# Attention beside a gated feed-forward: value matmuls of eight chunks together, ten probability buffers, last products in the buffer of the sums

## The chip, the cores and the metric

The kernel runs on the 8 cores of one Trainium2 chip. Each core does the same program on its own half of one of four sequences. The time is device microseconds of the slowest core. The kernel before takes 3196.95 us (median of 3 runs, 3195.98 to 3197.18).

## The reference

One layer, batch 4, 4096 positions, width 1024, everything in float32:

```python
def attn(x):                       # 16 heads of 64
    qk = x @ Wqk + bqk ; v = x @ Wv + bv
    s = q @ k.T / sqrt(64), causal mask
    return softmax(s) @ v
x = x + attn(layernorm(x))
h = silu(n @ w1.T * s1) * (n @ w2.T * s2)     # n = layernorm(x), 1024 -> 4096
h = gelu(h @ h1.T * sh1) ; h = gelu(h @ h2.T * sh2)    # 4096 -> 4096
x = x + h @ w3.T * s3                         # 4096 -> 1024
```

## The kernel before

A core holds the keys and values of all 4096 positions of its sequence and every second tile of 128 queries, 2048 in all, in four groups g = 0 to 3 of 512 queries. A head pair hp (0 to 7) of a group goes over E = 8g + 8 chunks of 128 keys (8, 16, 24, 32), the last eight of them masked. For one chunk, `scores` (L385) makes two matmuls of 64 rows, one per head, that lie side by side in the array; ScalarE makes the exponentials of both heads in one instruction (L842) into one of NP = 6 buffers of `ptb`; VectorE multiplies the masked chunks by the mask (L652) and adds each chunk to the running sums `sacc` (L657, L659); `av` (L398) makes two value matmuls of 64 columns that accumulate in the PSUM bank `pav` over all chunks of the pair.

There are two parts. In the first (0 to 428 us of the profiled core), eight blocks of 512 positions are normalised and projected to K, Q and V (L488, L496, L503), and the attention of group 0 runs in between, one chunk a step. In the second, four feed-forward blocks b = 0 to 3 of 512 rows run one after the other: the gated pair w1, w2 (L538), the two square layers h1 and h2 (L559: 64 outputs of 32 matmuls each, into `pf[0]` and `pf[1]` in turn), and w3 (L581). Attention of group b + 1 is laid into h1 and h2 of block b, two chunks a step: after the matmuls ic = 7 and ic = 23 of an output, PE takes as many steps as `steps_at` (L186) gives. That is 67 steps for group 1, 99 for group 2 and 128 for group 3, on 128 places. Of the tail after the last step (values, denominators, transposes) that of group 3 falls into w3.

The order on every engine is written out by hand, by the same generators (`attention` in pe, dve and act). Within a step PE does the scores of chunks c and c + 1, and on every second step, where c is a multiple of 4, the value matmuls of the four chunks before c (at c = 0 the last four of the pair before). In this text such a bunch is called a lump: 8 matmuls. Scores of chunk m wait for the exponential of chunk m - 2 (L391), since there are two score buffers (in group 0 one, L389). The exponential of chunk m waits for the value matmuls and the sum of chunk m - NP (`earlier`, L178). ScalarE does the exponentials of the steps of an output and then the Gelu of that output (L904); between the two functions it loads its table.

The functions on VectorE that read `pav` (L666, `take_values`) and the products of w3 (`y_out`, L713) are the other ones that the change comes near. `y_out` multiplies a w3 result into one of two buffers `ytmp` of their own (L716) and adds it to the rows (L720). On the queue of POOL the values of pair n are loaded (L318) once the last value matmul of pair n - 2 is done. During L894 and L895 two of the `ptb` buffers serve as scratch, and buffers 0 to 3 hold the normalised rows.

```python
for c in range(0, E, k):
    ...
    if c % 4 == 0:
        for j in range(4):
            if c > 0:
                av(g, hp, c - 4 + j)
            elif hp > 0:
                av(g, hp - 1, E - 4 + j)
    yield
```

Of the kernel before, what the change touches and what calls it, by code (L numbers as in the profile page):

```python
# [7 lines left out]
F32 = mybir.dt.float32  # L8
BF16 = mybir.dt.bfloat16
AF = mybir.ActivationFunctionType  # L10
ALU = mybir.AluOpType
# [4 lines left out]
NGRP = 4  # L16
EPS = 1e-5
NU = 88
NP = 6
NT = 24  # L20


def _build(exact):
# [22 lines left out]
    sb = lambda name, shape, dt: es.enter_context(nc.sbuf_tensor(name, shape, dt))  # L46
# [6 lines left out]
    s3b = sb("s3b_t", [128, D], F32)  # L53
# [13 lines left out]
    qb = sb("qb", [128, 8, 512], BF16)  # L67
    ptb = sb("ptb", [128, NP, 1024], BF16)
    xn2_fm = sb("xn2_fm", [128, 8, 512], BF16)
    sacc = sb("sacc", [128, 2, 512], F32)  # L70
# [2 lines left out]
    rz = sb("rz", [128, 8], F32)  # L73
    ao = sb("ao", [128, 512], F32)
    at = sb("at", [128, 512], F32)
    ytmp = [sb(f"ytmp{i}", [128, 512], F32) for i in range(2)]


    es_a = ExitStack()
# [51 lines left out]
    acc3 = [pf[0][:], pf[1][:], psc[1][:, 0:512], psc[1][:, 512:1024]]  # L131
# [21 lines left out]
    s_mm3, s_yt, s_y = sem("s_mm3"), sem("s_yt"), sem("s_y")  # L153
# [3 lines left out]
    E_of = lambda g: 8 * g + 8  # L157
    pair_n = lambda g, hp: g * 8 + hp
# [16 lines left out]
    def sc_buf(m):  # L175
        return psc[0] if m <= group_end(0) else psc[(m - 1) % 2]

    def earlier(g, hp, c, k):  # L178

        if c >= k:  # L180
            return g, hp, c - k
        n = pair_n(g, hp) - 1
        return (n // 8, n % 8, E_of(n // 8) - k + c) if n >= 0 else None

    def steps_at(g, slot):

# [166 lines left out]
    def pe(tensor):  # L353
# [31 lines left out]
        def scores(g, hp, c):  # L385
            n, m, aw = pair_n(g, hp), chunk_n(g, hp, c), aw_of(g, c)
            if g == 0:
                if m > 1:
                    tensor.wait_ge(s_exp, m - 1)  # L389
            else:  # L390
                tensor.wait_ge(s_exp, m - 2)  # L391
            for rt in (0, 64):
                ins = tensor.matmul(sc_buf(m)[:, rt * 8 + aw:rt * 8 + 512],  # L393
                                    keys(n)[rt:rt + 64, c * 128:(c + 1) * 128], qb[rt:rt + 64, hp, aw:512],
                                    start=True, stop=True)
            ins.then_inc(s_sc, 1)

        def av(g, hp, c):  # L398
            n, m, aw = pair_n(g, hp), chunk_n(g, hp, c), aw_of(g, c)
            if c == 0:  # L400
                if g == 0:
                    tensor.wait_ge(s_v0[n % 2], 16 * (n // 2 + 1))
                else:
                    tensor.wait_ge(s_vld[n % 2], 16 * (n // 2 - 3))
                if n > 0:
                    tensor.wait_ge(s_ao, n)
            tensor.wait_ge(s_exp, m)
            if c >= 8 * g:
                tensor.wait_ge(s_msk, n * 8 + c - 8 * g + 1)
            for pi in range(2):  # L410
                ins = tensor.matmul(pav[pi * 64:(pi + 1) * 64, aw:512],  # L411
                                    values(n)[:, c * 128 + pi * 64:c * 128 + (pi + 1) * 64],
                                    ptb[:, (m - 1) % NP, pi * 512 + aw:(pi + 1) * 512],
                                    start=(c == 0), stop=(c == E_of(g) - 1), skip_group_check=True)
            ins.then_inc(s_av, 1)

        def denominators(n):
            tensor.wait_ge(s_hl, n + 1)
            if n > 0:
                tensor.wait_ge(s_x2, n)  # L420
            for t in range(4):
                for pi in range(2):
                    for part, first in ((s_hi, True), (s_lo, False)):
                        ins = tensor.matmul(pz[:, 2 * t + pi:2 * t + pi + 1], part[:, pi, t * 128:(t + 1) * 128],
                                            ones[:, 0:1], start=first, stop=not first)
            ins.then_inc(s_zb, 1)

        def out_transposes(n):
            tensor.wait_ge(s_ao, n + 1)
            tensor.wait_ge(s_rz, n + 1)  # L430
            for t in range(4):
                ins = tensor.transpose(pz[:, t * 128:(t + 1) * 128], ao[:, t * 128:(t + 1) * 128], identf[:])
            ins.then_inc(s_aot, 1)

        def attention(g, k):

            E = E_of(g)
            if g == 0:
                tensor.wait_ge(s_q0, 16)
            else:  # L440
                tensor.wait_ge(s_qld, 16 * g)
                tensor.wait_ge(s_ev12, 32 * g)
            for hp in range(8):
                n = pair_n(g, hp)
                if g == 0:
                    tensor.wait_ge(s_k0[n % 2], 16 * (n // 2 + 1))
                else:
                    tensor.wait_ge(s_kld[n % 2], 16 * (n // 2 - 3))
                for c in range(0, E, k):
                    if c == 6 and hp > 0:  # L450
                        out_transposes(n - 1)
                    for j in range(k):
                        scores(g, hp, c + j)
                    if c == 2 and hp > 0:
                        denominators(n - 1)
                    if c % 4 == 0:
                        for j in range(4):
                            if c > 0:
                                av(g, hp, c - 4 + j)
                            elif hp > 0:  # L460
                                av(g, hp - 1, E - 4 + j)
                    yield
            for j in range(4):
                av(g, 7, E - 4 + j)
            yield
            denominators(pair_n(g, 7))
            yield
            out_transposes(pair_n(g, 7))
            yield

        tensor.wait_ge(s_id, 16)
        for t in range(4):
            if t >= 2:
                tensor.wait_ge(s_xf, tr_n(0, t - 2))
            ln_transposes(0, t, xn_tm, pt[t % 2])
        tensor.wait_ge(s_ini, 1)
        more = attention(0, 1)
        for a in range(NBLK):
            xn = xn_fm[a % 2]
            tensor.wait_ge(s_xf, tr_n(a, 3))  # L480
            for r in range(NT):
                bank_free(a, r)
                dst = pk[r % 3]
# [14 lines left out]
                else:  # L498
                    t, half = (r - 16) // 2, r % 2
# [15 lines left out]

        for b in range(NGRP):
            more = attention(b + 1, 2) if b + 1 < NGRP else iter(())

            def attend(k):
# [44 lines left out]
            for u8 in range(8):  # L564
                half, icg = u8 // 4, u8 % 4
# [27 lines left out]
    def dve(vector):  # L593
# [51 lines left out]
        def chunk(g, hp, c):  # L645

            n, m, aw = pair_n(g, hp), chunk_n(g, hp, c), aw_of(g, c)
            p_ = halves(ptb[:, (m - 1) % NP, :])
            vector.wait_ge(s_exp, m)
# [6 lines left out]
            if c == 1:  # L656
                vector.tensor_tensor(sacc[:], halves(ptb[:, (m - 2) % NP, :]), p_, ALU.add).then_inc(s_sac, 1)  # L657
            elif c > 1:
# [52 lines left out]
        def y_out(b, half):  # L711
            xb = xr[b % 2]
            for t in range(4):  # L713
                n = b * 8 + half * 4 + t
                vector.wait_ge(s_mm3, mm3_n(b, half * 4 + 3, t))
                vector.tensor_tensor(ytmp[t % 2][:], acc3[t], s3b[:, half * 512:(half + 1) * 512], ALU.mult  # L716
                                     ).then_inc(s_yt, 1)
                vector.wait_ge(s_yt, n + 1)
                dst = xb[:, t, half * 512:(half + 1) * 512]
                vector.tensor_tensor(dst, ytmp[t % 2][:], dst, ALU.add).then_inc(s_y, 1)  # L720

        vector.memset(rec4[1][:], 1.0).then_inc(s_warm, 1)
        vector.memset(ones[:], 1.0)
# [16 lines left out]
        for a in range(NBLK):  # L740
            i = a + 1
            for r in range(NT):
# [19 lines left out]
                if r >= 16:  # L762
                    t, half = (r - 16) // 2, r % 2
# [49 lines left out]
    def act(scalar):  # L813
# [14 lines left out]
        def attention(g, k):  # L828
            E = E_of(g)
            if g < 2:  # L830
                scalar.wait_ge(s_mbp, g + 1)
            for hp in range(8):
                n = pair_n(g, hp)
                for c0 in range(0, E, k):
                    for c in range(c0, c0 + k):
                        m, aw = chunk_n(g, hp, c), aw_of(g, c)
                        scalar.wait_ge(s_sc, m)
                        old = earlier(g, hp, c, NP)
                        if old:
                            scalar.wait_ge(s_av, chunk_n(*old))  # L840
                            scalar.wait_ge(s_sac, sac_n(*old))
                        scalar.activation(halves(ptb[:, (m - 1) % NP, :])[:, :, aw:512],  # L842
                                          halves(sc_buf(m)[:])[:, :, aw:512],
                                          AF.Exp, scale=0.125, bias=mbp[:, n:n + 1]).then_inc(s_exp, 1)
                    yield
# [127 lines left out]
```

## Time and profile before

| | |
|---|---|
| median of 3 runs | 3196.95 us |
| the profiled execution | 3195.41 us |
| its span, slowest core (core 6) | 3193.8 us |
| spans of the 8 cores | 3183.8 to 3193.8 us |
| PE busy | 3112.1 us (97%) |
| ScalarE busy | 1574.0 us (49%) |
| VectorE busy | 1109.0 us (35%) |
| value matmuls | 1280, in 160 lumps of 8: 16, 32, 48 and 64 in groups 0 to 3 |

The table is to be read with the order above: the shares of ScalarE and VectorE are means over parts in which they do very different amounts. The span is 1.6 us shorter than the time of the same execution, and that execution is 1.5 us below the median.

### The profile page before, as it was taken

What the parts mean: (1) busy time and instruction counts of PE and PEld (TensorE: products, weight loads), DVE (VectorE), ACT (ScalarE), POOL (GpSimd) and SP (SyncE); (2) the same over time, 40 slices, a digit from 0 to 9 for tenths busy, and PEclk for the clock granted to TensorE, in tenths of its full rate; (3) what the DMA queues carried; (4) which work ended last, traced back from release to release, by engine and by line L of the source; (5) the groups of instructions that cost most, each with busy time, mean ns of one, the idle gap of its engine ahead of it and who ended that gap; (6) DMA issues with size and microseconds to landing.
All of it is one profiled execution on the core that took longest, in us unless ns stands there. A gap on an engine that the chain in (4) does not pass through costs nothing.

```text
span 3193.8 us, 45145 instructions; the slowest of 8 cores (3183.8 to 3193.8 us)
## 1 busy us (share of the span) xinstructions
PE 3112.1 (97%) x16201; PEld 1389.9 (44%) x16514; DVE 1109.0 (35%) x1596; ACT 1574.0 (49%) x1741; POOL 174.5 (5%) x222
## 2 busy tenths in 40 slices
PE   6999999999999999999999999999999999999999
PEld 3544444444444444444444444444444444444444
DVE  2466721333333213444444313555555510000001
ACT  2445434666666136677776136777777523010100
POOL 2333310000000000000000000000000000000000
PEclk9999999999999999999999999999999999999999
DMA  9533164444444553444444553444433354444444
GB/s 185 174 99 111 63 218 150 144 141 158 147 145 164 184 188 133 143 160 144 146 139 145 202 187 128 143 146 152 158 139 119 124 176 148 158 146 157 149 154 145
DMA packets 83044, 480.26 MB, mean 150 GB/s; under 512 B 8592, under 2 KB 14992, under 8 KB 35216
## 3 DMA queue, kind: packets, MB, share of 16 engines
q1 hardware_dynamic: 60528, 396.62, 36.9%
q0 software_dynamic: 22304, 80.75, 8.2%
q8 instruction: 141, 2.31, 0.3%
q14 instruction: 71, 0.58, 0.1%
HBM read 454.27 MB, written 29.36 MB: 151 GB/s over the span
## 4 chain that ended last, share of the span: by engine, by line
PE 94%; DMA 2%; issue 1%; DVE 1%; ACT 1%; DVEq 0%; POOL 0%; ACTq 0%; SPq 0%; POOLq 0%
PE pf L559 55%; PE psc L538 13%; PE psc L393 5%; PE pav L411 4%; PE pf L581 3%; PE psc L581 3%; PE pf L503 2%; DMA wv_bf<-wv 2%; PE pf L488 1%; PE pk L503 1%; PE pf L496 1%; PE pn L366 1%; PE pk L488 1%; PE pk L496 1%; DMA wring<-wall 0%
## 5 line engine op out<-in xcount | busy, mean ns | idle before, releaser
L559 PE MATMUL pf<-bbuf,wring 128*128 128x512 bf16 x3987 | 900.0, 379 | 7.8 <-issue 2.9
L559 PE MATMUL pf<-abuf,wring 128*128 128x512 bf16 x3991 | 899.4, 379 | 8.0 <-issue 3.3
L659 DVE TENSOR_TENSOR sacc<-sacc,ptb 128x1024 f32<-128x1024 f32 (+3 forms) x576 | 605.1, 1051 | 411.5 <-ACT ptb L842 372.0
L842 ACT ACTIVATE ptb<-psc,mbp 128x1024 bf16<-128x1024 f32 (+3 forms) x640 | 599.6, 983 | 207.8 <-PE psc L393 199.6
L559 PEld LDWEIGHTS pf<-abuf,wring 128*128 128x128 bf16 x4096 | 388.8, 98 | 495.6 <-issue 44.4
L559 PEld LDWEIGHTS pf<-bbuf,wring 128*128 128x128 bf16 x4096 | 388.7, 98 | 493.2 <-issue 42.2
L538 PE MATMUL psc<-xn_fm,wring 128*128 128x512 bf16 x2008 | 440.7, 379 | 5.2 <-DMA wring<-wall 1.9
L842 ACT ACT_TABLE_LOAD x194 | 248.9, 1283 | 164.4 <-PE psc L393 161.0
L904 ACT ACT_TABLE_LOAD x190 | 243.8, 1283 | 155.0 <-PE pf L559 152.7
L538 PEld LDWEIGHTS psc<-xn_fm,wring 128*128 128x128 bf16 x2048 | 200.2, 98 | 244.9 <-issue 3.9
L894 ACT ACTIVATE ptb<-psc,c_s 128x512 bf16<-128x512 f32 x128 | 88.0, 687 | 268.5 <-PE psc L538 268.4
L652 DVE TENSOR_TENSOR ptb<-ptb,maskt 128x256 bf16<-128x256 bf16 x256 | 79.9, 312 | 349.2 <-ACT ptb L842 348.8
L716 DVE TENSOR_TENSOR ytmp<-pf,s3b_t 128x512 f32<-128x512 f32 x16 | 11.1, 691 | 543.6 <-PE pf L581 543.6
L904 ACT ACTIVATE abuf<-pf,c_sh 128x512 bf16<-128x512 f32 x128 | 88.0, 687 | 218.5 <-PE pf L559 217.4
L793 DVE TENSOR_TENSOR abuf<-ptb 128x512 bf16<-128x512 bf16 x128 | 54.5, 425 | 392.5 <-ACT ptb L895 385.5
L393 PE MATMUL psc<-qb,kb 64*128 64x512 bf16 (+3 forms) x1280 | 180.7, 350 | 7.0 <-ACT ptb L842 6.9
L904 ACT ACTIVATE bbuf<-pf,c_sh 128x512 bf16<-128x512 f32 x128 | 88.0, 687 | 192.7 <-PE pf L559 191.5
L411 PE MATMUL pav<-ptb,vb 128*64 128x512 bf16 (+3 forms) x1280 | 150.3, 355 | 2.0 <-DVE ptb L652 1.8
L581 PE MATMUL pf<-wring,abuf 128*128 128x512 bf16 x501 | 115.0, 379 | 0.6
L581 PE MATMUL psc<-wring,abuf 128*128 128x512 bf16 x501 | 115.0, 379 | 0.6
L393 PEld LDWEIGHTS psc<-qb,kb 64*128 64x128 bf16 x1280 | 40.6, 94 | 145.7 <-issue 144.6
L411 PEld LDWEIGHTS pav<-ptb,vb 128*64 128x64 bf16 x1280 | 60.0, 109 | 87.1 <-issue 59.9
(92 smaller groups left out, 1538.7 us busy)
## 6 DMA issues: line engine op xcount, KB each, us to landing
wring<-wall SPq DMA_DIRECT2D x352, 1024.0 KB, 5.7
xr<-x_kv SPq DMA_DIRECT2D x8, 2048.0 KB, 10.8
k_sp<-kst POOLq DMA_DIRECT2D x8, 1024.0 KB, 5.2
v_sp<-vst POOLq DMA_DIRECT2D x8, 1024.0 KB, 5.4
kb<-k_sp POOLq DMA_DIRECT2D x8, 1024.0 KB, 6.1
vb<-v_sp POOLq DMA_DIRECT2D x8, 1024.0 KB, 7.0
xr<-x_kv POOLq DMA_DIRECT2D x3, 2048.0 KB, 13.1
kb<-k_sp POOLq DMA_DIRECT2D x8, 768.0 KB, 5.5
```

The lines of the kernel that those rows point to most:

```text
L393: ins = tensor.matmul(sc_buf(m)[:, rt * 8 + aw:rt * 8 + 512], keys(n)[rt:rt + 64, c * 128:(c + 1) * 128], qb[rt:rt + 64, hp, aw:512], star ...
L411: ins = tensor.matmul(pav[pi * 64:(pi + 1) * 64, aw:512], values(n)[:, c * 128 + pi * 64:c * 128 + (pi + 1) * 64], ptb[:, (m - 1) % NP, pi ...
L488: ins = tensor.matmul(dst[:], wqk_bf[:, ic, 1024 + r * 128:1152 + r * 128], xn[:, ic, :], start=(ic == 0), stop=(ic == 7))
L503: ins = tensor.matmul(dst[:], xn[:, ic, t * 128:(t + 1) * 128], wv_bf[:, ic, half * 512:(half + 1) * 512], start=(ic == 0), stop=(ic == 7))
L538: ins = tensor.matmul(w12_bank(oc, s_), wt[:, oc % 2, s_, ic, :], xn2_fm[:, ic, :], start=(ic == 0), stop=(ic == 7))
L559: ins = tensor.matmul(pf[oc % 2][:], wt[:, ic, :], src[:, ic, :], start=(ic == 0), stop=(ic == 31))
L581: ins = tensor.matmul(acc3[t], abuf[:, ic, t * 128:(t + 1) * 128], wt[:, j, :], start=(ic == 0), stop=(ic == 31))
L652: vector.tensor_tensor(p_[:, :, aw:aw + 128], p_[:, :, aw:aw + 128], maskt[:, rel % 2:rel % 2 + 1, :].to_broadcast([128, 2, 128]), ALU.mul ...
L659: vector.tensor_tensor(sacc[:, :, aw:512], sacc[:, :, aw:512], p_[:, :, aw:512], ALU.add).then_inc(s_sac, 1)
L842: scalar.activation(halves(ptb[:, (m - 1) % NP, :])[:, :, aw:512], halves(sc_buf(m)[:])[:, :, aw:512], AF.Exp, scale=0.125, bias=mbp[:, n: ...
L894: scalar.activation(su[oc % 2], w12_bank(oc, 0), AF.Silu, scale=scc["s1"][:, oc:oc + 1])
L904: scalar.activation(dst[:, oc, :], pf[oc % 2][:], AF.Gelu, scale=scale[:, oc:oc + 1]).then_inc(s_evh, 1)
```

## The change

A lump is now of eight chunks, 16 matmuls, at steps where c is a multiple of 8: every fourth step in groups 1 to 3, and once a pair in group 0. To keep the exponentials of eight chunks and two more, `ptb` has ten buffers. The room for them comes in part from `ytmp`, which is now the two halves of `sacc`. `earlier` is rewritten, since ten chunks back from a pair of eight chunks can be two pairs back. All else is as it was.

```diff
-NP = 6
+NP = 10
+LUMP = 8
...
-    ytmp = [sb(f"ytmp{i}", [128, 512], F32) for i in range(2)]
+    ytmp = [sacc[:, i, :] for i in range(2)]
...
     def earlier(g, hp, c, k):
 
-        if c >= k:
-            return g, hp, c - k
-        n = pair_n(g, hp) - 1
-        return (n // 8, n % 8, E_of(n // 8) - k + c) if n >= 0 else None
+        n, c = pair_n(g, hp), c - k
+        while c < 0:
+            n -= 1
+            if n < 0:
+                return None
+            c += E_of(n // 8)
+        return n // 8, n % 8, c
...
-                    if c % 4 == 0:
-                        for j in range(4):
+                    if c % LUMP == 0:
+                        for j in range(LUMP):
                             if c > 0:
-                                av(g, hp, c - 4 + j)
+                                av(g, hp, c - LUMP + j)
                             elif hp > 0:
-                                av(g, hp - 1, E - 4 + j)
+                                av(g, hp - 1, E - LUMP + j)
                     yield
-            for j in range(4):
-                av(g, 7, E - 4 + j)
+            for j in range(LUMP):
+                av(g, 7, E - LUMP + j)
...
-                vector.tensor_tensor(ytmp[t % 2][:], acc3[t], s3b[:, half * 512:(half + 1) * 512], ALU.mult
+                vector.tensor_tensor(ytmp[t % 2], acc3[t], s3b[:, half * 512:(half + 1) * 512], ALU.mult
```

## Rows read from the trace of the kernel before

**Rows 1.** The page: its head, and the chain that ended last, by engine

```profile
span 3193.8 us, 45145 instructions; the slowest of 8 cores (3183.8 to 3193.8 us)
PE 94%; DMA 2%; issue 1%; DVE 1%; ACT 1%; DVEq 0%; POOL 0%; ACTq 0%; SPq 0%; POOLq 0%
```

**Rows 2.** Windows: length, busy us (instructions) by engine, clock, DMA share, GB/s

```profile
140.00:428.00 288.00, 265.49 (x1722) 138.54 (x1747) 187.96 (x334) 135.19 (x188) 91.68 (x101) 0.96 0.32 105
538.00:1050.00 512.00, 508.13 (x2671) 221.12 (x2722) 170.22 (x232) 320.01 (x319) 9.00 (x17) 1.00 0.46 154
1219.00:1770.00 551.00, 544.59 (x2924) 230.12 (x2979) 247.72 (x297) 389.12 (x383) 9.02 (x17) 1.00 0.44 148
1938.00:2522.00 584.00, 579.62 (x3148) 234.49 (x3210) 323.24 (x354) 458.33 (x448) 6.38 (x12) 1.00 0.40 138
```

**Rows 3.** Waits of PE from 532 to 2573 us: us in total, times, longest

```profile
PE psc L393 <- ACT ptb L842: 0.9, 2, 0.6
```

**Rows 4.** Timeline of PE from 2036 us, group 3: start, us, what, count

```profile
2041.17 0.61 PE L393 MATMUL psc<-qb,kb 64*128 64x512 bf16 x4
2041.71 1.05 PE L411 MATMUL pav<-ptb,vb 128*64 128x512 bf16 x8
2042.69 3.63 PE L559 MATMUL pf<-abuf,wring 128*128 128x512 bf16 x16
2046.25 0.61 PE L393 MATMUL psc<-qb,kb 64*128 64x512 bf16 x4
2046.79 3.63 PE L559 MATMUL pf<-abuf,wring 128*128 128x512 bf16 x15
```

**Rows 5.** Timeline of ScalarE, same stretch

```profile
2041.81 1.28 ACT L842 ACT_TABLE_LOAD   x1
2043.11 2.12 ACT L842 ACTIVATE ptb<-psc,mbp 128x1024 bf16<-128x1024 f32 x2
```

**Rows 6.** Timeline of all engines from 1308 us, group 2, pair 1, chunks 12 and 14

```profile
1326.12 0.61 PE L393 MATMUL psc<-qb,kb 64*128 64x512 bf16 x4
1329.34 2.12 ACT L842 ACTIVATE ptb<-psc,mbp 128x1024 bf16<-128x1024 f32 x2
1331.20 0.79 PE L393 MATMUL psc<-qb,kb 64*128 64x512 bf16 x4
```

**Rows 7.** Timeline of all engines from 1436 us, group 2, pair 3, chunks 4 and 6

```profile
1437.59 0.61 PE L393 MATMUL psc<-qb,kb 64*128 64x512 bf16 x4
1440.41 2.12 ACT L842 ACTIVATE ptb<-psc,mbp 128x1024 bf16<-128x1024 f32 x2
1443.11 0.61 PE L393 MATMUL psc<-qb,kb 64*128 64x512 bf16 x4
```

**Rows 8.** Timeline of all engines from 1966 us, group 3, pair 0, chunks 12 and 14

```profile
1970.33 2.12 ACT L842 ACTIVATE ptb<-psc,mbp 128x1024 bf16<-128x1024 f32 x2
1973.26 0.61 PE L393 MATMUL psc<-qb,kb 64*128 64x512 bf16 x4
```

**Rows 9.** Timeline of PE in the projections, around two lumps of group 0

```profile
187.94 1.71 PE L411 MATMUL pav<-ptb,vb 128*64 128x512 bf16 x8 [0.20 <-issue]
348.47 0.29 PE L393 MATMUL psc<-qb,kb 64*128 64x128 bf16 x2 [3.46 <-ACT ptb L842]
359.01 0.52 PE L411 MATMUL pav<-ptb,vb 128*64 128x256 bf16 x8
```

**Rows 10.** Waits of VectorE from 532 to 2573 us

```profile
DVE ao L666 <- PE pav L411: 22.1, 17, 2.5
```

**Rows 11.** Timeline of all engines at the end of group 3: normalised rows, transposes

```profile
2542.26 4.64 ACT L821 ACTIVATE ptb<-xr,nb,rstd 128x1024 bf16<-128x1024 f32 x4 [0.36 <-DVE nb L610]
2565.40 1.06 PE L357 MATMUL pt<-identb,ptb 128*128 128x128 bf16 x16
```

**Rows 12.** DMA issues: size, median us to landing

```profile
vb<-v_sp POOLq DMA_DIRECT2D x8, 1024.0 KB, 7.0
```

More of the change, by code:

```diff
@@ L719, in y_out @@
                 dst = xb[:, t, half * 512:(half + 1) * 512]
-                vector.tensor_tensor(dst, ytmp[t % 2][:], dst, ALU.add).then_inc(s_y, 1)
+                vector.tensor_tensor(dst, ytmp[t % 2], dst, ALU.add).then_inc(s_y, 1)
         vector.memset(rec4[1][:], 1.0).then_inc(s_warm, 1)
```

## The prediction, made before the changed kernel ran

> **What bounds the kernel now.** I read the page first. The chain that ended last is 94% PE [rows 1], so the question is not which engine is busy but how closely PE's instructions follow each other. The windows by stage say where that holds. In the three stretches of h1 and h2 that carry attention PE is busy for 508 of 512 us, 545 of 551 and 580 of 584 us, at full clock; in the projections for 265 of 288, at a clock of 0.96 [rows 2]. ScalarE is at 62%, 71% and 78% in the three stretches, so it gets nearer from group to group (320 of 512, 389 of 551, 458 of 584). PE's waits over all of that, 532 to 2573 us, come to 0.9 us for exponentials [rows 3]. So in the second part PE sets the time, with instructions at their own pace, and only what a PE instruction itself costs can be won there. In the projections PE has stalls of several us that others end [rows 9].
>
> **What a lump costs.** The timeline of PE in group 3 shows it in one step [rows 4]. Sixteen L559 matmuls last 3.63 us, of which the last is 0.38 (the mean duration of such a matmul is 379 ns on the page); fifteen starts take 3.25 us, 0.217 us from start to start. Four scores begin at 2041.17 and the lump at 2041.71; the lump begins at 2041.71 and L559 goes on at 2042.69, 0.98 us later. Its four chunks (two matmuls side by side) would take 4 x 0.217 = 0.87 us at that pace. The lump's own row, 1.05 us, says the same: (1.05 - 0.38) / 3 = 0.22 from chunk to chunk inside, so what is above the pace lies at its two ends. Without a lump the step goes from scores to L559 in 0.54 us (2046.25 to 2046.79), and with one it goes from scores to the lump in 0.54 us as well. So a lump has a fixed price of 0.98 - 0.87 = 0.11 to 0.12 us, for one more change of the array's shape; I take 0.12.
>
> The page "TensorEngine Tiling (Array Packing)" of the Trainium skill, Key Properties, says that changing the tiling mode drains TensorE. Here a change costs less than that: with a full drain the next start would come no sooner than 0.38 us after the last one, 0.16 us above the pace, and the 72 lumps below would give 12 us rather than 9; by that estimate the time would be about 3187.
>
> **Lumps removed in groups 1 to 3.** 32 + 48 + 64 = 144 become 72. Their chunks are not removed, they are done up to four steps later, at the pace inside a lump. Gain: 72 x 0.12 = 8.6 us, all on the path, as PE is bound there.
>
> **What comes late next: the exponentials.** A lump also gave ScalarE time. Scores of a step need the exponentials of the step before (L391). After the change the step following c = 4, 12, 20, 28 comes 0.98 us sooner after its scores, and at a step's second chunk that decides. In group 3 the usual case is [rows 4, 5]: the two exponentials end at 2043.11 + 2.12 = 2045.23; the next step's second pair of scores starts at 2046.25 + 0.22 = 2046.47, after the change at 2045.49. That leaves 0.26 us. How much is needed is seen where PE does wait [rows 6]: exponentials end at 1331.46, and the scores that begin at 1331.20 last 0.79 instead of 0.61, so their second pair begins at 1331.20 + 0.79 - 0.39 = 1331.60; 0.14 us after the end. So the usual case of group 3 passes with 0.12 us to spare. I read all 72 removed lumps in this way. In group 3, 14 leave about 0.26, 16 leave 0.75 or more, and two leave 0.05 (the one at 1968.17: exponentials end 1972.45, second scores 1973.48 - 0.98 = 1972.50 [rows 8]), which costs 0.1 each. In group 1 none leaves less than 0.75. In group 2, where a table load falls on steps that follow a place without a step, 21 leave 0.26 or more and three do not. At 1326.12 ScalarE is already what PE waits for [rows 6]: there the whole 0.98 is lost. At 1437.59 and likewise at 1705.15 the exponentials end at 1442.53, and the second scores would start at 1443.11 + 0.22 - 0.98 = 1442.35, so they wait until 1442.67: 0.32 each [rows 7]. Together 0.98 + 0.64 + 0.2 = 1.8 us. Against that, the lumps that stay are longer, and two of today's short waits (0.17 each, like the one in rows 6) follow such a lump and go: 0.3 us back. Net 1.5 us. Second part: 8.6 - 1.5 = 7.1 us.
>
> **Group 0, in the projections.** 16 lumps become 8; 8 x 0.12 = 1.0 us. But here PE's stalls are ended by others. Where a moved lump of 0.87 us crosses a stall that doesn't move, it was done before the stall and is now done after it, and costs its 0.87. Pair 6 has its first lump at 339.3, then the stall of 3.46 us up to 348.47, then the second lump at 359.01 [rows 9]. I see two such pairs, so up to 1.7 us lost. On the other side the lump at 187.94 took 1.71 us at the low clock (0.91 in that stretch), and would be done later at the full one, 0.7 us cheaper. Later stalls take up both signs. I take 0, with ends of 2 us gained and 2 us lost; the nearest row to that is the stall itself, which is longer than any sum of shifts.
>
> **Edits at no cost.** `ytmp` in `sacc`: VectorE alone writes and reads both, in its own order, and y_out comes after the last sum of its group; no instruction, wait or size is added. If anything is lost, y_out has 16 products a kernel and most wait for PE. Ten buffers instead of six only loosen ScalarE's wait for L411 and L659. `take_values` at c = 0 stands on VectorE ahead of two sums; VectorE waits there already, 22.1 us in 17 times [rows 10], and now some 0.87 us longer, 24 times. Behind it on that engine are the sums of chunks 0 and 1, for which the exponentials ten chunks on wait, and the copy that the transposes need three steps later: 12 us of cover. The load of values on POOL's queue starts 0.87 us later and lands in 7.0 us [rows 12], but is now wanted at c = 8 instead of c = 4, two steps or 8 us later; its keys are ahead of it. On SP's queue the loads of group 0 stand behind the same value matmuls, and are wanted one whole pair later. The tail lump of group 3 pushes the last rows 0.87 us at most; they are normalised at 2546.90 and wanted at 2565.40 [rows 11].
>
> **Sum.** 3195.41 (profiled execution) - 7.1 = 3188.3; the median of the runs is 1.5 above that execution, 3196.95 - 7.1 = 3189.8.
>
> **Rivals.**
> - *Full gain.* The three tight steps of group 2 are caught by something that I don't see (a lump of 1.85 us ahead of them), and the projections give their 1.0 us or more. 8.6 + 1 to 2: 3186 to 3188.5. For it: no wait but 0.9 us now [rows 3].
> - *The projections, or more short waits, take some back.* Two crossings at 0.87, and 14 usual steps of group 3 that wait 0.1 to 0.2 since ScalarE's start slips by as much: 7.1 - 1.7 - 2 = 3 to 4 us of gain, 3191.2 to 3194.
> - *No gain per lump.* If what I count as an end of a lump belongs to the chunks (a pace of 0.245 us for each chunk, in any lump), merging gives nothing, and the waits of 1.5 us stay: 3197 to 3198.5. Against it: 0.22 inside the lump [rows 4]. The page "TensorE: Matmul & The Clock Gate" of the Trainium skill, Part 3, says that a weight load overlaps running matmuls only where the row group differs; all value matmuls use all rows, so by it each would show its load, and the number of loads stays; the 0.22 speaks against that.
> - *Slower: ScalarE becomes the bound in the steps without a lump.* There are 56 removed lumps in groups 2 and 3. For 3203.4 (0.2% above) they would have to cost 8.6 + 6.4 = 15 us, 0.27 each, against 0.03 now. With 0.12 to spare in the usual case, the exponentials would have to end 0.39 us later than today. It decides from there; ScalarE at 78% in group 3 [rows 2] is for it, and that each exponential pair is released by scores that don't move is against it.
>
> **How the numbers follow.** The forecast, 3188.5 to 3191.2, has 0.50; full gain 0.20; partly given back 0.18; no gain 0.08; slower 0.04. Predicted 3189.8. The range of 8 in 10 takes the forecast, most of the next two: 3186.3 to 3193.5. A measurement of this kernel tells about 0.2% (6.4 us) from no change, so the bound for faster is 3190.6. The forecast has some three quarters of its 0.50 below it; with the full gain 0.58 for faster, 0.38 within, 0.04 for slower.
>
> **What would show it.** Lumps as L411 x16 of 7 x 0.217 + 0.02 + 0.38 = 1.92 us, from their start to the next L559 1.85 us: each step right. The step after c = 4 at 0.54 + 3.56 = 4.10 us from scores to scores. PE's wait for exponentials from 532 to 2573 us at 2 to 3 us instead of 0.9: the tight steps, three of them in group 2. w1 and w2 of block 3 begin some 7 us sooner, counted from those of block 0. Wrong if the x16 row is near 2.1 (no gain per lump), if the wait for exponentials is over 5 us (ScalarE), or if block 0 begins by over 2 us earlier or later (projections).

## The result, and the profile after

The changed kernel takes 3184.43 us in the median of its six executions against 3196.44 us for the kernel before in the same series; the ratio is 0.9962 (95% interval 0.9949 to 0.9975). By the ratio that is 12 us less, where 7.1 were forecast; 3184.4 lies below the range, which ended at 3186.3. The profiled execution took 3181.86 us, its span on the slowest core (core 7) 3180.3 us. Some executions (two of these six) had one die or both at a lower clock; ratios and the times given from here on leave them out (the median of the other four is 3183.7 us), and of e8 and e11 below the stretches are read on the four cores of the other die.

The page of the changed kernel: head, the head's PE, VectorE and ScalarE, and the chain by engine.

```profile
span 3180.3 us, 45450 instructions; the slowest of 8 cores (3173.1 to 3180.3 us)
PE 3119.6 (98%) x16514; PEld 1395.6 (44%) x16514; DVE 1106.5 (35%) x1596; ACT 1573.8 (49%) x1741; POOL 175.8 (6%) x222
PE 94%; DMA 2%; ACT 1%; DVE 1%; issue 1%; DVEq 0%; POOL 0%; SPq 0%; ACTq 0%; POOLq 0%
```

PE's share of the chain is what it was [rows 1]. In the code of the changed kernel the lines stand four further down: scores L397, value matmuls L415, h1 and h2 L563.

The length of each stage is read from the timeline, from its first matmul to that of the next. Medians of the eight cores, in us; in groups 1 to 3 and after them the cores agree within 0.2.

| stretch | before | after | difference |
|---|---|---|---|
| first scores to first matmul of w1, w2 (projections with group 0) | 277.9 | 272.1 | -5.8 |
| h1, h2 with group 1 (16 lumps fewer) | 511.3 | 509.4 | -2.0 |
| h1, h2 with group 2 (24 fewer) | 550.4 | 550.1 | -0.3 |
| h1, h2 with group 3 (32 fewer) | 582.8 | 578.4 | -4.5 |
| w3 of block 2, with the tail of group 3 | 59.4 | 60.1 | +0.7 |
| w1, w2 of blocks 1 to 3; block 3's h1, h2; other w3 | | | 0.0 |

So the second part gave 6.1 us, of 7.1 forecast, and the projections gave 5.8, where 0 was forecast. The timeline of PE of the changed kernel in group 3, core 7 (as in [rows 4]):

```profile
2038.96 0.60 PE L397 MATMUL psc<-qb,kb 64*128 64x512 bf16 x4
2039.50 1.92 PE L415 MATMUL pav<-ptb,vb 128*64 128x512 bf16 x16
2041.35 3.63 PE L563 MATMUL pf<-abuf,wring 128*128 128x512 bf16 x16
2044.91 0.61 PE L397 MATMUL psc<-qb,kb 64*128 64x512 bf16 x4
2045.44 3.63 PE L563 MATMUL pf<-abuf,wring 128*128 128x512 bf16 x16
2049.00 0.61 PE L397 MATMUL psc<-qb,kb 64*128 64x512 bf16 x4
```

A lump of sixteen lasts 1.92 us and holds PE for 2041.35 - 2039.50 = 1.85 us, as forecast; two of eight held it for 1.96. A step without a lump takes 2049.00 - 2044.91 = 4.09 us from scores to scores, with no wait (4.10 was forecast).

PE's waits of the changed kernel from 532 to 2573 us (as in [rows 3]), and the timeline of PE and ScalarE at one of them, pair 1 of group 2, after chunk 12:

```profile
PE psc L397 <- ACT ptb L846: 4.0, 10, 0.6
```

```profile
1313.41 1.28 ACT L846 ACT_TABLE_LOAD   x1 [3.63 <-PE psc L397]
1314.70 2.12 ACT L846 ACTIVATE ptb<-psc,mbp 128x1024 bf16<-128x1024 f32 x2
1316.84 1.28 ACT L908 ACT_TABLE_LOAD   x1
1318.14 0.69 ACT L908 ACTIVATE bbuf<-pf,c_sh 128x512 bf16<-128x512 f32 x1
1318.84 1.28 ACT L846 ACT_TABLE_LOAD   x1
1320.14 4.26 ACT L846 ACTIVATE ptb<-psc,mbp 128x1024 bf16<-128x1024 f32 x4
1321.40 0.39 PE L397 MATMUL psc<-qb,kb 64*128 64x512 bf16 x2 [0.31 <-ACT ptb L846]
1322.40 0.39 PE L397 MATMUL psc<-qb,kb 64*128 64x512 bf16 x2 [0.61 <-ACT ptb L846]
```

The wait grew from 0.9 to 4.0 us, where 2 to 3 were forecast. On ScalarE, a step that comes after a place without one begins with a table load; then come its exponentials, two more loads around a Gelu, and the next exponentials, and PE is at the third step before they end. There are four such pairs of 0.31 and 0.61 us in group 2; one of them was there before.

In the projections, PE's longest stall ahead of scores is what changed most [rows 9: 3.46 us]. The timeline of PE of the changed kernel, core 7:

```profile
346.25 0.23 PE L397 MATMUL psc<-qb,kb 64*128 64x128 bf16 x2 [1.94 <-ACT ptb L846]
```

Counted from the first scores (at 145.1 us before and 149.5 after on core 7), the stall ends at 199.3 us before and at 196.8 now, 2.5 us sooner. It ends when ScalarE has the square root of the layer norm behind it, and ScalarE waits for VectorE's L605 (L609 in the changed kernel). On core 7 of the kernel before, VectorE's timeline ahead of it reads:

```profile
329.73 1.14 DVE L652 TENSOR_TENSOR ptb<-ptb,maskt 128x256 bf16<-128x256 bf16 x1
335.81 0.28 DVE L652 TENSOR_TENSOR ptb<-ptb,maskt 128x256 bf16<-128x256 bf16 x1
336.18 1.69 DVE L659 TENSOR_TENSOR sacc<-sacc,ptb 128x768 f32<-128x768 f32 x1
339.64 0.78 DVE L603 TENSOR_SCALAR tmp<-mv 128x4 f32<-128x4 f32 x1
340.49 0.18 DVE L605 RECIPROCAL rec<-tmp 128x4 f32<-128x4 f32 x1
```

POOL's timeline on the same core, kernel before: the squares of K that lie over three of them.

```profile
329.68 1.04 POOL L293 TENSOR_TENSOR ksq<-kst 128x512 bf16<-128x512 bf16 x1 [1.01 <-ACT kst L865]
336.01 1.04 POOL L293 TENSOR_TENSOR ksq<-kst 128x512 bf16<-128x512 bf16 x1 [0.42 <-ACT kst L865]
339.34 1.04 POOL L293 TENSOR_TENSOR ksq<-kst 128x512 bf16<-128x512 bf16 x1 [2.29 <-ACT kst L865]
```

And the same places in the changed kernel, core 7, VectorE and then POOL:

```profile
333.34 0.28 DVE L656 TENSOR_TENSOR ptb<-ptb,maskt 128x256 bf16<-128x256 bf16 x1
338.56 0.27 DVE L656 TENSOR_TENSOR ptb<-ptb,maskt 128x256 bf16<-128x256 bf16 x1
338.93 0.96 DVE L663 TENSOR_TENSOR sacc<-sacc,ptb 128x768 f32<-128x768 f32 x1
341.66 0.17 DVE L607 TENSOR_SCALAR tmp<-mv 128x4 f32<-128x4 f32 x1
341.90 0.18 DVE L609 RECIPROCAL rec<-tmp 128x4 f32<-128x4 f32 x1
```

```profile
334.35 1.49 POOL L297 TENSOR_TENSOR ksq<-kst 128x512 bf16<-128x512 bf16 x1 [1.12 <-ACT kst L869]
338.95 2.83 POOL L297 TENSOR_TENSOR ksq<-kst 128x512 bf16<-128x512 bf16 x2 [0.60 <-ACT kst L869]
```

The mask product (L652), the sum (L659) and L603 took 1.14, 1.69 and 0.78 us before; they take 0.28, 0.96 and 0.17 after, 2.2 us less in all. Before, each of the three began while a square of POOL ran (329.73 in 329.68 to 330.72, and so on) and ended later by about what was left of it. What changed is who comes first. Counted from the first scores, the mask product begins 0.8 us sooner (183.8 instead of 184.6) and the square that lay over it 0.2 us later (184.8 instead of 184.6), so that product is over when the square begins; and the sum at 338.93 begins just ahead of the square at 338.95, and there it is POOL whose two squares take 2.83 us instead of twice 1.04. L605 came at 340.49 - 145.1 = 195.4 us before and comes at 341.90 - 149.5 = 192.4 us now.

The clock adds to that. Windows of core 7, kernel before and changed kernel, each between the same two places of the code (from the lengths of the sixth of the eight blocks to those of the seventh, and on to those of the eighth); the columns are those of [rows 2]:

```profile
302.50:356.10 53.60, 49.92 (x325) 25.72 (x324) 38.22 (x66) 26.02 (x38) 17.65 (x19) 0.97 0.30 102
356.10:406.80 50.70, 47.05 (x312) 25.32 (x312) 30.11 (x53) 20.97 (x31) 16.11 (x19) 0.97 0.18 59
```

```profile
307.00:357.10 50.10, 48.16 (x325) 25.15 (x324) 36.72 (x66) 26.30 (x38) 19.17 (x19) 1.00 0.34 113
357.10:405.30 48.20, 45.09 (x311) 24.40 (x310) 30.11 (x53) 20.61 (x30) 16.05 (x19) 1.00 0.14 47
```

3.5 and 2.5 us are gained here, the whole of the projections' gain on this core; up to 302.50 the two kernels are 0.1 us apart. The granted clock was 0.97 in both windows before, and is 1.00 after. Within the windows of the kernel before there are two places of 3.4 us each in which it was 0.50, that is 1.2 GHz, each behind a stall:

```profile
344.50:347.90 3.40, 3.40 (x18) 2.34 (x17) 3.14 (x7) 1.31 (x4) 2.42 (x3) 0.50 0.09 33
399.10:402.50 3.40, 3.40 (x18) 2.38 (x17) 0.00 (x0) 0.94 (x4) 2.20 (x4) 0.50 0.00 0
```

At half the clock each costs 1.7 us of PE's full pace, 3.4 in all. With the 2.5 us by which the stall ends sooner that makes 5.9, against 5.8 measured. All eight cores of the kernel before have both slow places; in the changed kernel six cores have neither, and cores 2 and 6 have the second alone (273.9 and 274.5 us of projections). The length of the stall alone does not decide: the first slow place came behind a stall of 3.46 us and is gone with one of 1.94, but the second came behind a wait of 2.27 us, and in the changed kernel the clock stays at 2.4 GHz behind one of 2.28 us at the same place (PE, core 7, before and after; eight equal matmuls take 1.71 and 1.03 us):

```profile
398.94 1.71 PE L496 MATMUL pf<-xn_fm,wqk_bf 128*128 128x256 bf16 x8 [2.27 <-ACT qst L872]
399.18 1.03 PE L500 MATMUL pf<-xn_fm,wqk_bf 128*128 128x256 bf16 x8 [2.28 <-ACT qst L876]
```

What decides there stays open. The length of the projections differs from core to core: 277.1 to 280.7 us before, 270.8 to 274.5 after.

### The profile page after: what moved, and what is told of

Same layout as the page of the kernel before. It is cut to its first block, busy times and chain, and to the rows that moved or that the text cites. A ratio compares the mean times of both kernels' runs of the same rounds, so it can differ in the third digit from the quotient of the medians.

```text
span 3180.3 us, 45450 instructions; the slowest of 8 cores (3173.1 to 3180.3 us)
## 1 busy us (share of the span) xinstructions
PE 3119.6 (98%) x16514; PEld 1395.6 (44%) x16514; DVE 1106.5 (35%) x1596; ACT 1573.8 (49%) x1741; POOL 175.8 (6%) x222
## 4 chain that ended last, share of the span: by engine, by line
PE 94%; DMA 2%; ACT 1%; DVE 1%; issue 1%; DVEq 0%; POOL 0%; SPq 0%; ACTq 0%; POOLq 0%
PE pf L563 56%; PE psc L542 13%; PE psc L397 5%; PE pav L415 4%; PE pf L585 3%; PE psc L585 3%; PE pf L507 2%; PE pf L492 2%; DMA wv_bf<-wv 2%; PE pk L507 1%; PE pf L500 1%; PE pn L370 1%; ACT ptb L846 1%; PE pk L492 1%; PE pk L500 0%
## 5 line engine op out<-in xcount | busy, mean ns | idle before, releaser
L563 PE MATMUL pf<-bbuf,wring 128*128 128x512 bf16 x4096 | 910.2, 379 | 0.0
L563 PE MATMUL pf<-abuf,wring 128*128 128x512 bf16 x4096 | 909.9, 379 | 0.0
L563 PEld LDWEIGHTS pf<-abuf,wring 128*128 128x128 bf16 x4096 | 388.9, 98 | 493.5 <-issue 42.4
L563 PEld LDWEIGHTS pf<-bbuf,wring 128*128 128x128 bf16 x4096 | 388.8, 98 | 491.3 <-issue 40.5
L720 DVE TENSOR_TENSOR sacc<-pf,s3b_t 128x512 f32<-128x512 f32 x16 | 11.1, 691 | 543.6 <-PE pf L585 543.6
L397 PE MATMUL psc<-qb,kb 64*128 64x512 bf16 (+3 forms) x1280 | 180.4, 350 | 8.5 <-ACT ptb L846 8.5
L415 PE MATMUL pav<-ptb,vb 128*64 128x512 bf16 (+3 forms) x1280 | 134.8, 350 | 0.8 <-DVE ptb L656 0.8
L397 PEld LDWEIGHTS psc<-qb,kb 64*128 64x128 bf16 x1280 | 42.0, 94 | 147.2 <-issue 146.1
L415 PEld LDWEIGHTS pav<-ptb,vb 128*64 128x64 bf16 x1280 | 66.2, 109 | 73.3 <-issue 33.1
```

The costliest lines, as they stand in the source:

```text
L415: ins = tensor.matmul(pav[pi * 64:(pi + 1) * 64, aw:512], values(n)[:, c * 128 + pi * 64:c * 128 + (pi + 1) * 64], ptb[:, (m - 1) % NP, pi ...
L563: ins = tensor.matmul(pf[oc % 2][:], wt[:, ic, :], src[:, ic, :], start=(ic == 0), stop=(ic == 31))
```

## The experiments

**e1, lumps of eight in group 0 alone.**

```diff
-LUMP = 8
+LUMP = (8, 4, 4, 4)
...
-                    if c % LUMP == 0:
-                        for j in range(LUMP):
+                    if c % LUMP[g] == 0:
+                        for j in range(LUMP[g]):
...
```

> The changed kernel with lumps of eight chunks in group 0 alone; groups 1 to 3 keep lumps of four (with ten buffers). The change gained 12 us by the medians, 7 were forecast. From the first scores to the first matmul of w1, w2 the cores took 277.1 to 280.7 us before and 270.8 to 274.5 after, where I had forecast no difference. Theory (the projections gained, through the lumps of group 0 and nothing else): that stretch at 271 to 275 us, the rest of the kernel as before, total 5 to 6 us below the kernel before, 3190.5 to 3191.5. Rival 1 (it is the ten buffers or the new addresses): the same here, and the same again with buffers alone. Rival 2 (the gain in the projections comes from elsewhere, or is a difference between executions): within 1.5 us of before, 3195 to 3198.

Measured: 3189.65 us, ratio 0.9981 (0.9970 to 0.9991). Projections 271.0 to 274.0 us (median 272.1), all other stretches as before. The gain in the projections is real and comes from the lumps of group 0.

**e2, lumps of eight in groups 1 to 3 alone.**

```diff
-LUMP = 8
+LUMP = (4, 8, 8, 8)
...
```

The uses of `LUMP` are edited as in e1; so they are in e4.

> The changed kernel with lumps of eight in groups 1 to 3 and lumps of four in group 0. Theory (each removed lump gives 0.12 us, some of it taken by exponentials in group 2): the stretches of h1 and h2 with attention at 509.4, 550.1 and 578.4 us against 511.3, 550.4 and 582.8, w3 of block 2 at 60.1 against 59.4; total 6.1 us below before, 3190 to 3191; projections at 277 to 281 us. Rival (the buffers made the projections faster): 12 us below before, 3184 to 3185.

Measured: 3188.97 us, ratio 0.9979 (0.9967 to 0.9991). Stretches 509.4, 550.1, 578.4 and 60.1, as in the changed kernel; projections 277.2 to 280.6. The two halves of the change add up: 0.0019 + 0.0021 against 0.0038 by the ratios, whose intervals are wide, and stretch by stretch to 0.1 us.

**e3, ten buffers and the products in `sacc`, lumps of four.**

```diff
-LUMP = 8
+LUMP = 4
```

> Ten buffers and the products in the buffer of the sums, lumps of four everywhere. Theory (these cost and give nothing): all stages as before within 0.1 us, projections 277 to 281 us, total 3195 to 3198. Rival (ScalarE no longer waits for the sum of six chunks back, and that starts the layer norms of the projections earlier): projections at 271 to 275 us, total 3190 to 3191.

Measured: 3195.63 us, ratio 1.0001 (0.9989 to 1.0012), stages of the second part within 0.1 us of before, projections 277.8 to 280.7. The buffers and `ytmp` alone give nothing. The median of the projections is 279.7 us here and 278.9 in e2, against 277.9 in the kernel before, so from run to run it moves by some 2 us; the ranges of the cores are nearly the same.

**e4, lumps of two in groups 1 to 3.**

```diff
-LUMP = 8
+LUMP = (8, 2, 2, 2)
...
```

> Lumps of two chunks in groups 1 to 3 (at every step), eight in group 0: 288 lumps there instead of the 72 of the changed kernel. Theory (0.12 us per lump, with no dependence on its length): 216 more lumps, 25.9 us, less some 5 us of waits for exponentials in groups 2 and 3 that go because each step gets its share of value matmuls; stretches of h1 and h2 at 509.4 + 5.9 = 515.3, 550.1 + 8.6 - 4 = 554 to 555 and 578.4 + 11.5 = 589 to 590; total 3203 to 3206. Rival (the price belongs to the chunks): stretches as in the kernel before, total 3184 to 3191.

Measured: 3205.53 us in one execution; stretches 515.8, 555.8 and 591.3. Against lumps of eight, group 1 has 48 lumps more and 6.4 us more, 0.134 each; group 3 has 96 more and 12.9 us more, 0.7 of which is the tail that went from h2 to w3 and back, so 0.127 each; group 2 has 72 more and 5.7 us more, 0.08 each, since all but 0.4 of the 4.0 us of waits for exponentials are gone. The price is that of the lump and not of the chunk, and 0.12 was right; the stretches came out 0.5 to 2 us longer than expected.

**e5, the kernel before with short squares on POOL**, over 8 of the 512 columns of K, and of the 256 of Q in the same way. The lengths that the squares are for are then not those of the reference; the buffers are set to one at the start.

```diff
-                gp.tensor_tensor(ksq[:, kc, :], kst[:, kc, :], kst[:, kc, :], ALU.mult).then_inc(s_ksq, 1)
+                gp.tensor_tensor(ksq[:, kc, 0:8], kst[:, kc, 0:8], kst[:, kc, 0:8], ALU.mult).then_inc(s_ksq, 1)
...
```

> The kernel before, but the squares of K and Q that POOL makes in the projections (0.9 us each in the mean, 128 of them) are over 8 of the 512 or 256 columns, so the lengths that bound the exponentials are computed from those alone and from ones set at the start. Theory (the projections gained because VectorE's instructions, some stretched when a square of POOL runs, as the mask product 1.14 instead of 0.28 us and the sum 1.69 instead of 0.96, were stretched less often in the changed kernel ahead of the layer norm that ends PE's stall of 3.46 us): without long squares the stretched durations go, and projections from first scores to w1, w2 fall from 277.9 to 270 to 273 us; total 3188 to 3192. Rival (POOL has no part, PE's shift of 0.87 us alone moved the stalls): within 1.5 us of before, 276 to 279 us.

Measured: 3183.70 us, ratio 0.9962 (0.9947 to 0.9976). Projections 266.5 to 267.9 us, 10.1 less than before by the medians, where 5 to 8 were expected. The groups by line of VectorE for the mask product (L652, 64 of them), from 140 us to the end of the projections, before (core 7) and in e5 (core 5):

```profile
L652 DVE TENSOR_TENSOR ptb<-ptb,maskt 128x256 bf16<-128x256 bf16 x64 | 24.6, 384 | 41.5 <-ACT ptb L842 41.2
```

```profile
L652 DVE TENSOR_TENSOR ptb<-ptb,maskt 128x256 bf16<-128x256 bf16 x64 | 18.5, 289 | 47.4 <-ACT ptb L844 47.2
```

Mean 384 ns with long squares, 289 with short ones. POOL's squares cost the kernel before about 10 us. Another way to that cost would be that an engine waits for a square itself; but over the projections no wait of 0.15 us or more of PE, ScalarE or VectorE is put down to POOL, on any core of the kernel before or of the changed one. What is left is the length of VectorE's instructions, with what the clock adds to it.

**e6, the changed kernel with the same short squares.**

> The changed kernel with the same short squares. Theory: what lumps of eight in group 0 are worth without POOL's part is their own 8 x 0.12 and some stall, 0.5 to 2 us below the kernel before with short squares, so 269 to 272 us for the projections and a difference of the two totals of 7 to 8 us instead of 12. Rival (POOL has no part): 5 to 6 us between the projections of the two, as with long squares.

Measured: 3177.11 us, ratio 0.9940 (0.9921 to 0.9960). Projections 263.2 to 264.7 us on seven cores, 267.8 on one. Between e5 and e6 the projections differ by 3.2 us and the totals by 7.0, where with long squares it was 5.8 and 12. The theory had 0.5 to 2 for the projections, the rival 5 to 6; the measurement lies between. So squares account for 2.6 of the 5.8 us, and 3.2 come with the lumps themselves: 8 x 0.12 = 1.0 for the ends, and the rest in shorter stalls (core 5 of e5 and of e6: the wait of a Q projection 2.9 against 2.3 us, and waits of 0.5, 0.5 and 0.2 us in total at three lines are gone). I didn't take that rest apart.

**e7, the changed kernel with pair 5 of group 0 in two lumps of four.**

```diff
+SPLIT = (5,)
...
+                    if g == 0 and c == 4 and hp in SPLIT:
+                        for j in range(4):
+                            av(g, hp, j)
                     if c % LUMP == 0:
                         for j in range(LUMP):
...
-                            elif hp > 0:
+                            elif hp > 0 and not (g == 0 and hp - 1 in SPLIT and j < 4):
```

> The changed kernel, but pair 5 of group 0 keeps its two lumps of four. In the traces the two kernels run alike (0.07 us apart) until that pair's first lump, 22 us after the fifth block's lengths; without it VectorE's chain is 0.82 us ahead, POOL's squares soon are 0.24 behind, and the layer norm ends 3.0 us sooner. Theory (this relative shift of 1.06 us decides): with that lump back, the projections take 275 to 278 us, total 3188 to 3190, for one lump. Rival (each removed lump of group 0 gives its share): 0.1 to 0.9 us above the changed kernel, projections 271 to 273 us.

Measured: projections 277.2 to 277.9 us on six cores and 274.8 and 274.9 on two, median 277.3, so 5.2 us of 5.8 are lost again with one lump of eight that is split. The total (3185.9, 3188.7 and 3192.1 us in three executions; ratio 0.9962, 0.9907 to 1.0017) fits but tells little by itself. Waits of PE from 140 to 430 us, e7, core 4:

```profile
PE psc L398 <- ACT ptb L850: 6.8, 3, 4.3
```

The longest wait for exponentials is 4.3 us, against 1.94 in the changed kernel. VectorE on the same core, at the three places that were stretched in the kernel before:

```profile
332.07 1.14 DVE L660 TENSOR_TENSOR ptb<-ptb,maskt 128x256 bf16<-128x256 bf16 x1
338.52 1.69 DVE L667 TENSOR_TENSOR sacc<-sacc,ptb 128x768 f32<-128x768 f32 x1
341.99 0.30 DVE L611 TENSOR_SCALAR tmp<-mv 128x4 f32<-128x4 f32 x1
```

The mask product and the sum are back at 1.14 and 1.69 us, the third instruction is at 0.30 instead of 0.17, and all eight cores have both slow places of the clock again. What one lump is worth here is not its own 0.12 us.

**e8 and e9, steps of group 2 laid out by output**, twice the same kernel, e9 for its time.

```diff
         n = 4 * E_of(g) + (3 if g + 1 < NGRP else 0)
+        if g == 2:
+            both = (slot // 2 + 1) * n // 64 - slot // 2 * n // 64
+            return (both + 1) // 2 if slot % 2 == 0 else both // 2
         return (slot + 1) * n // 128 - slot * n // 128
```

> The changed kernel with the steps of group 2 laid out by output: an output that takes one step takes it after ic = 7, one that takes two has them after ic = 7 and ic = 23, same total. Theory (group 2 gained only 0.3 us from 24 removed lumps since exponentials that start with a table load now end too late in steps after ic = 23: four waits of 1.1 us and two of 0.3): with this order the table load falls behind an output's end and three of the four and both short ones go, stretch of group 2 from 550.1 to 546 to 547 us, total 3180 to 3181.5. Rival (the waits come with the number of exponentials per output and move elsewhere): 549.5 to 550.5 us.

> The changed kernel with the steps of group 2 laid out by output, once more, for its time: its stretch of group 2 was 545.0 us against 550.1, more than the 546 to 547 expected, since the fourth long wait went too. Theory: 5.1 us below the changed kernel, 3179 to 3180. Rival (something behind takes it back): 3183 to 3185.

Measured: e9 in three executions 3178.6 to 3179.6 us, ratio 0.9948 (0.9932 to 0.9964); one of e8, 3177.1. Group 2's stretch takes 545.0 us in both, 5.1 less than in the changed kernel; the fourth long wait, from the start of the group, went as well. PE's waits from 532 to 2573 us in e9, core 3:

```profile
PE pt L364 <- DVE xn_fm L622: 1.8, 3, 0.6
PE psc L400 <- issue: 0.2, 1, 0.2
```

No row for exponentials is left that the view lists. By the ratio this version is 16 to 17 us below the kernel before, and it leaves nothing of the computation out. That it beats the changed kernel too is shown by the 5.1 us of the stretch, the same on every core; the two intervals of the totals overlap.

**e10, pair 5 in two lumps (e7) and short squares (e5) together.**

> The changed kernel with pair 5 of group 0 in two lumps of four, and with the squares of POOL over 8 columns. Bringing back that lump cost the projections 5.4 us with long squares (277.5 against 272.1). Theory (it costs that through collisions of VectorE with POOL's squares): without long squares it costs 0.1 to 1.5 us, projections 264.7 to 266.5. Rival (it costs that through PE's own order alone): 269 to 271 us.

Measured: 3176.4 us, ratio 0.9937 (0.9921 to 0.9953); projections 263.1 to 264.5 us, 0.2 below e6. With long squares that split lump cost 5.2 us, with short ones it costs nothing. So it costs nothing by itself, and PE's own order is out as a cause; with the rows of e7 and without any wait for a square, it costs by moving VectorE's instructions under POOL's squares, and by what the clock adds.

**e11, e8 with the squares on ScalarE instead of POOL.**

```diff
+                if 1 <= r < 17:
+                    k = r - 1
+                    if k == 0 and a > 0:
+                        scalar.wait_ge(s_tr, len_n(a - 1, 1))
+                    scalar.wait_ge(s_kev, 16 * a + k + 1)
+                    src, dst = (kst, ksq) if k < 8 else (qst, qsq)
+                    scalar.activation(dst[:, k % 8, :], src[:, k % 8, :], AF.Square).then_inc(s_ksq, 1)
...
```

> The kernel with the places of group 2 laid out by output, with the squares on ScalarE (one each round, from the bf16 values) instead of POOL. Theory (collisions of VectorE with POOL cost the projections 7.5 us in the changed kernel): 16 squares of about 0.6 us in each block of some 50 us, in which ScalarE is busy for less than half, cost less than they free: projections 266 to 271 us, total 3174 to 3179. Rival (ScalarE's squares delay the exponentials and the evictions that PE waits for): projections 272 to 280 us, total 3180 to 3187.

Measured: 3176.9 us, ratio 0.9950 (0.9932 to 0.9968); projections 271.2 to 272.2 us on the four cores. No instruction of VectorE is stretched any more, but the projections are no shorter than those of the changed kernel, and 7.5 us longer than in e6: the length is that of the rival's lower edge, the total within the theory's bounds. ScalarE's squares seem to take back what the move gives. PE waits 6.8 us in five times for exponentials (core 4), against 4.5 in three in e6 (core 5), and the granted clock is 0.98 against 0.99; the difference wasn't taken apart further. The total can't be told from that of e9 by the two intervals.

## Why the prediction was wrong

The sign, the bound and the price of a lump held. The time missed the range by 1.9 us, through one term, the projections; a second one, group 2, was too good by 1.3 us and hid a part of it. Of the signs of being wrong that the prediction names, the one for the projections came: the first scores to block 0 take 5.8 us less. From block 0 on the gain is 6.1 us, where "some 7" was named.

- *The price of a lump, 0.12 us.* Right: group 1 gave 1.97 us for 16, 0.123 each, and e4 has 0.127 to 0.134 for more lumps. The rival "no gain per lump" is out: 1.85 us for sixteen matmuls, and (1.92 - 0.38) / 7 = 0.22 from chunk to chunk in the long lump, as in the short one. The page "TensorE: Matmul & The Clock Gate" of the Trainium skill, Part 3, has a weight load overlap only where the row group differs; the 0.22 us do not bear that out for these tiles. The page "TensorEngine Tiling (Array Packing)" of the Trainium skill, Key Properties, has a drain at each change of mode; the measured price is below the 0.16 us that I had estimated for a full one, and the measurement decides.
- *Group 3.* Forecast 32 x 0.12 - 0.2 = 3.6; measured 4.5 - 0.7 = 3.8. Two waits of 0.1 us are there as forecast, but not where I had read them: at 1968.17 [rows 8] none came, and the two stand before chunk 23 of pairs 3 and 7 (2198.43 and 2488.56 us on core 7). That their sum came out is luck.
- *Group 2: the term was mis-sized.* Forecast 24 x 0.12 - 1.6 + 0.3 = 1.6, measured 0.3. I read the slack only at the step right behind each removed lump. In pairs 0 and 4 the late exponentials are those of chunk 14, one step further on, where a wait of 0.17 stood already; without the lump at c = 12 it became 1.1. These two cost 1.8 us more than I had; two further short waits of 0.17, behind chunk 10 of pairs 3 and 7, went and gave 0.3 back. That makes 0.1, against 0.3 measured. The wait named at 1326.12, and the two of 0.32, came as forecast.
- *The step that failed: "Group 0, in the projections. I take 0, with ends of 2 us gained and 2 us lost".* It was 5.8 gained, and the bounds were argued from PE's shift of 0.87 us alone. I took the stall of 3.46 us as given ("a stall that doesn't move"), since VectorE and ScalarE end it. But VectorE's instructions there aren't of fixed length: with the relative shift of about 1 us between VectorE and POOL three of them lost 2.2 us, L605 came 3.0 us sooner, the stall ended 2.5 us sooner, and two places at half the clock (3.4 us) went. The sum had no term for either. The crossings that I priced at 0.87 each as a loss need be none where the chain that ends the stall starts with PE's earlier work and so moves along.
- *Edits at no cost.* Right, e3.
- *The rivals.* "Full gain" pointed the right way, but with 1 to 2 us in the projections, and without the waits in group 2, which came. "Take some back" is out: the projections moved the other way. "Slower through ScalarE" is out: 4.0 us of waits, not 15.

## What to carry to other kernels

Where one engine sets the time, read what each change of its array's shape costs from start to start, and count changes rather than matmuls; merging moves slack away from the engine next to it, so check that slack two steps behind each place, not one. A stall that other engines end is not a fixed amount: before bounding an edit that shifts them against each other, look in the trace for instructions of one form with several durations (0.28 and 1.14 us here), find what runs over the long ones, and take into the range the sum of what is stretched on the chain that ends the stall (2.2 us here), and what the clock can add to it (3.4 us here).

## What the runs showed of the hardware

- An instruction of VectorE with two inputs in SBUF, and the small TENSOR_SCALAR (0.17 to 0.96 us), was stretched when it began while POOL multiplied in SBUF, to about the end of that square; in the kernel before by some 15 us in all over the projections (the sum, over VectorE's instructions, of what each took above the shortest of its form, where that was over 0.1 us), in e5 and e6, with 8 columns, not once. The page "SBUF — State Buffer" of the Trainium skill, Who interferes with whom, has the cause: VectorE with two SBUF inputs and a GpSimd instruction that reads SBUF share a port pair, and who issues first keeps it for the whole instruction. The trace agrees in both directions: the product at 329.73 ends at 330.87, behind a square that ended at 330.72, and behind a sum that began 0.02 us ahead of it the square at 338.95 of the changed kernel is the one that lasts longer.
- The sum of the stretched durations hardly changed between the two kernels (15.6 and 14.3 us on core 7), but 2.2 us of them left the one chain that counted, and that was worth more than their length, since PE's clock stayed at 2.4 GHz (0.97 against 1.00 in two windows), where it had been 1.2 GHz for 3.4 us twice.
- A change of the array's shape costs 0.12 to 0.13 us per lump of value matmuls, whether the lump has 2, 4 or 8 chunks.
